# Projecting keys and values and taking the first block's maxima in one stage

## The diff under test

The projection moves into the block that projects the queries, and the first block's maxima are taken in the same loop: while chunk c is scored from `k_out` in SBUF, chunk c+1 is projected. K has one pair of PSUM banks. ScalarE casts all three parts out of PSUM, and between the casts TensorE subtracts the part in place with a matmul by a diagonal matrix (`less_high`, `less_mid`). V comes with its column of ones from one 144-column product and a one-row product with the bias, and ScalarE copies it out. GpSimd keeps the latest chunk in `k_last` and `v_last` and the first in `k_first`, which were loaded from HBM. The queries are stored part by part, and the first block's 256 columns are loaded apart from the rest. K and V still go to HBM for the later stages, which begin at stage 1 and are as before but for the loads and set-up work of GpSimd, which now begin with stage 1. `scores_one`, the maxima's reduction and their closing are moved out into functions and unchanged.

```diff
@@ load and store (SyncE)
-                    sp.wait_ge(q_written, 2 * (len(Q_PARTS) + 1) * 16)
-                    sp.dma_start(q_all[:, :, :], q_dram).then_inc(q_loaded, 16)
-                    each_chunk(sp, n, body)
...
+                    sp.dma_start(q_all[:, :, 0:QB], q_dram[:, :, 0:QB]).then_inc(q_first_in, 16)
+                    sp.dma_start(q_all[:, :, QB:S], q_dram[:, :, QB:S]).then_inc(q_loaded, 16)
+
+                    def store(c, s):
+                        sp.wait_ge(k_ready, c * 2 + 2)
+                        sp.sem_inc(sp_passed2, 1)
+                        sp.dma_start(k_dram[bass.ds(c, 1)].rearrange("c r p k -> (c r) (p k)"), k_out[:, s, :]
+                                     ).then_inc(kv_written[s], 16)
...
+                    def body(c, s):
+                        sp.wait_ge(masked, c + 1)
+                        sp.sem_inc(sp_passed2, 1)
+                        sp.wait_ge(v_in_psum, c + 1)
+                        sp.sem_inc(sp_passed2, 1)
+                        load_chunk(sp, c + 2, s)
+                        store(c + 1, 1 - s)
+
+                    each_chunk(sp, m, body)
+                    sp.wait_ge(max_rows_ready, 1)
+                    store_maxima(sp, 0, 0)
@@ GpSimd
+                    def body(c, s):
+                        pool.wait_ge(k_in_psum, c * 2 + 2)
+                        pool.sem_inc(pool_passed, 1)
+                        prepare(c + 2, s, (c - s) * 24 + 96)
+                        keep(c + 1, 1 - s)
@@ ScalarE
-                        nc.scalar.copy(flat(k_high, s), kbanks(s)).then_inc(high_ready, 1)
-                        load_chunk(act, c + 2, s)
-
-                        act.wait_ge(k_ready, c + 1)
-                        for b in range(2):
-                            act.wait_ge(rest_ready, c * 2 + (b + 5))
-                            nc.scalar.copy(flat(k_mid, s)[:, b, :], flat(k_rest, s)[:, b, :]).then_inc(mid_ready, 1)
...
+                    def split(c, s, free):
+
+                        for b in range(2):
+                            act.wait_ge(k_in_psum, c * 2 + (b + 1))
+                            act.sem_inc(act_passed, 1)
+                            nc.scalar.copy(k_high[:, b, :], kbank(b)).then_inc(high_ready, 1)
+                        for b in range(2):
+                            act.wait_ge(rest_in_psum, c * 2 + (b + 1))
+                            act.sem_inc(act_passed, 1)
+                            nc.scalar.copy(k_mid[:, b, :], kbank(b)).then_inc(mid_ready, 1)
+                        act.wait_ge(v_in_psum, c + 1)
+                        act.sem_inc(act_passed, 1)
+                        free()
+                        nc.scalar.copy(vv[:, s, :, :].rearrange("k h d -> k (h d)"), ps[0:KC, VB, 0:H * (DK + 1)]
+                                       ).then_inc(v_ready, 1)
+                        for b in range(2):
+                            act.wait_ge(low_in_psum, c * 2 + (b + 1))
+                            act.sem_inc(act_passed, 1)
+                            nc.scalar.copy(k_out[:, s, 4 * KC * b:4 * KC * b + 4 * KC], kbank(b)).then_inc(k_ready, 1)
@@ TensorE
+                    def project(c, s, b):
+                        for i in range(4):
+                            bank = ps[:, KB0 + b, KC * i:KC * i + KC]
+                            nc.tensor.matmul(bank, wk[:, 4 * b + i, :], ctx_m[:, s, :], start=i == 0, stop=False,
+                                             skip_group_check=True)
+                            last = nc.tensor.matmul(bank, bk[:, 4 * b + i, :], rows_m[:, s, :], start=False, stop=True,
+                                                    skip_group_check=True)
+                        last.then_inc(k_in_psum, 1)
+
+                    def less_the_high(c, b):
+                        pe.wait_ge(high_ready, c * 2 + (b + 1))
+                        nc.tensor.matmul(kbank(b), less_high[:, :], k_high[:, b, :], start=False, stop=True,
+                                         skip_group_check=True).then_inc(rest_in_psum, 1)
...
+                    def project_v(s):
+                        bank = ps[0:KC, VB, 0:H * (DK + 1)]
+                        nc.tensor.matmul(bank, ctx_in[:, s, :], wv9[:, :, :].rearrange("p h d -> p (h d)"),
+                                         start=True, stop=False)
+                        nc.tensor.matmul(bank, valid[0:1, s, :], bv9[0:1, :, :].rearrange("p h d -> p (h d)"),
+                                         start=False, stop=True).then_inc(v_in_psum, 1)
...
+                    pe.wait_ge(q_first_in, 16)
 
                     def body(c, s):
...
+                        pe.wait_ge(k_ready, c * 2 + 2)
+                        pe.wait_ge(masked, c + 2)
+                        scores_one(pe, c, k_tile, 0, 0)
+                        project(c + 1, 1 - s, 0)
+                        scores_one(pe, c, k_tile, 1, 0)
+                        project(c + 1, 1 - s, 1)
+                        less_the_high(c + 1, 0)
+                        scores_one(pe, c, k_tile, 2, 0)
+                        less_the_high(c + 1, 1)
+                        less_the_mid(c + 1, 0)
                         pe.wait_ge(v_ready, c + 1)
...
+                        project_v(1 - s)
+                        scores_one(pe, c, k_tile, 3, 0)
+                        less_the_mid(c + 1, 1)
+
+                    each_chunk(pe, m, body)
+                    pe.wait_ge(last_copied, m * 2 + 2)
+                    for g in range(NG):
+                        scores_one(pe, m, lambda r, pair: k_last[r, pair, :], g, 0)
+                    transpose_maxima(pe, 0, n)
@@ VectorE
-                            nc.vector.scalar_tensor_tensor(flat(k_rest, s)[:, b, :], flat(k_high, s)[:, b, :],
-                                                           const[:, C_KA:C_KA + 1], kbanks(s)[:, b, :],
-                                                           ALU.mult, ALU.add).then_inc(rest_ready, 1)
...
+                    n, m = counts(dve)
+                    open_stage(dve, own, 0)
+                    each_chunk(dve, m, lambda c, s: reduce_scores(dve, 0, c, s))
+                    reduce_scores(dve, 0, m, 2)
+                    close_stage(dve, own, 0)
@@ the stages after it
-                    for stage in range(NB + 1):
+                    for stage in range(1, NB + 1):
```

More of the change, by code:

```diff
@@ L238, in load_valid @@
-            def load_valid(eng, off, s):
-                eng.dma_start(valid[:, s, :], a["valid"][bass.ds(off, KC), :]).then_inc(valid_in[s], 16)
+            max_t, max_rows_ready = sem("max_t"), sem("max_rows_ready")
+            max_rows_in = [sem(f"max_rows_in{half}") for half in range(2)]
+            stage_sems = []
+            for stage in range(NB + 1):
+                names = ["k_one_in0", "k_one_in1", "kv_two_in0", "kv_two_in1", "s1_ready", "s1_free", "mx_ready",
+                         "s2_ready", "s2_free", "p_free"]
+                stage_sems.append({n: nc.alloc_semaphore(name=f"{n}_st{stage}") for n in names})
@@ new lines, in build, with store_maxima, scores_one @@
+            S1, S2, AC = 0, 4, 6
+            S1_START, P_START = 6, 6
+            def store_maxima(eng, stage, half):
+                for j in range(3):
+                    r = ROWS * half + ROW_MAX + j
+                    eng.dma_start(q_all[r:r + 1, :, QB * stage:QB * stage + QB],
+                                  neg_p[NP * half:NP * half + NP, j, :]).then_inc(max_rows_in[half], 16)
+            def scores_one(pe, c, k_tile, g, stage, heads=range(2)):
+                z, q1 = stage_sems[stage], QB * stage
+                if 0 in heads:
+                    pe.wait_ge(z["s1_free"], c * 4 + (g + S1_START - 1))
+                for jj in heads:
+                    for qt in range(QT):
+                        q, col = q1 + P * qt, KC * (2 * jj + qt)
+                        for half in range(2):
+                            r = slice(ROWS * half, ROWS * half + ROWS)
+                            last = nc.tensor.matmul(ps[:, S1 + 2 * (g % 2) + half, col:col + KC],
+                                                    q_all[r, 2 * g + jj, q:q + P], k_tile(r, 2 * g + jj),
+                                                    start=True, stop=True)
+                if 1 in heads:
+                    last.then_inc(z["s1_ready"], 1)
@@ new lines, in open_stage, with reduce_scores @@
+            def open_stage(dve, own, stage):
+                own(nc.vector.memset(run_max[:, :, :], -3.0e38))
+                dve.sem_inc(stage_sems[stage]["mx_ready"], 1)
+                dve.sem_inc(stage_sems[stage]["s1_free"], S1_START)
+            def reduce_scores(dve, stage, c, s):
+                z = stage_sems[stage]
+                for g in range(NG):
+                    dve.wait_ge(z["s1_ready"], c * 4 + (g + 1))
+                    b = S1 + 2 * (g % 2)
+                    nc.vector.tensor_reduce(
+                        mx[:, s, :, 2 * g:2 * g + 2, :].rearrange("p a n t -> p a (n t)"),
```

(162 more changed lines are left out.)

252 lines of the change are left out of this document (73 added, 179 removed).

## The program it belongs to

```python
def _L0_xattn_ref(query, key, value, mask, Wq, bq, Wk, bk, Wv, bv, Wo, bo):
    def _proj(x, W, b):
        y = jnp.einsum('bsd,ed->bse', x, W) + b
        return y.reshape(x.shape[0], -1, H, DK).transpose(0, 2, 1, 3)
    q = _proj(query, Wq, bq)
    k = _proj(key, Wk, bk)
    v = _proj(value, Wv, bv)
    scores = jnp.einsum('bhqd,bhkd->bhqk', q, k) / np.sqrt(DK)
    m = mask[:, None, :, :]
    scores = jnp.where(m == 0, jnp.float32(-1000000000.0), scores)
    p = jax.nn.softmax(scores, axis=-1)
    x = jnp.einsum('bhqk,bhkd->bhqd', p, v)
    ...
x = x + jnp.tanh(g_xattn[0]) * _L0_xattn_ref(_layernorm(x, axis=-1), ctx_1024, ctx_1024, mask_Bx1xS2_ik0, ...)
x = x + jnp.tanh(g_ffn[0]) * _L0_ffn_ref(_layernorm(x, axis=-1), ...)
```

## Where the time went without the edit

| | |
|---|---|
| median of three runs | 817.3 us |
| the profiled execution | 817.09 us, span 815.3 us |
| mean granted TensorE clock | 0.881 |
| TensorE matmul busy | 628.4 us (77%) |
| VectorE busy | 504.0 us (62%) |
| ScalarE busy | 377.9 us (46%) |
| projection, first cast to last subtraction | 45.83 to 103.8 us |
| first block's maxima, first to last reduction | 108.91 to 163.28 us |

### Profiler output for the unedited kernel

One profiled execution on the slowest core, in us unless ns is written; L12 is line 12 of the kernel. 1 busy time (PEld: TensorE's weight loads), 2 busy tenths in 40 slices (PEclk: granted clock), 3 DMA queues, 4 the chain that ended last, 5 costly groups with the idle time before them and its releaser, 6 DMA issues. The chain is left out here.

```text
span 815.3 us, 16937 instructions
## 1 busy us (share of the span) xinstructions
PE 628.4 (77%) x5274; PEld 396.3 (49%) x5274; DVE 504.0 (62%) x825; ACT 377.9 (46%) x871; POOL 264.5 (32%) x248
## 2 busy tenths in 40 slices
PE   2085633469989979987776597899998768999995
PEld 1075522234434434442224465555554746888884
DVE  5135577967867867870004767777776345666665
ACT  1123300027657656766872122556654134666663
POOL 6023154000000000000000436544544017888883
PEclk9577855569989989999998599899999968999999
DMA  3643256123223213311221100000000006555540
GB/s 93 123 139 86 56 123 150 38 61 115 87 60 89 87 32 106 98 59 51 66 73 29 36 1 1 1 1 2 1 1 1 1 25 229 179 176 176 179 138 27
DMA packets 48756, 61.06 MB, mean 75 GB/s; under 512 B 14605, under 2 KB 42415, under 8 KB 48580
## 3 DMA queue, kind: packets, MB, share of 16 engines
q1 hardware_dynamic: 44132, 56.42, 23.0%
q0 software_dynamic: 1696, 2.74, 1.6%
q10 hardware_dynamic: 2880, 1.29, 0.9%
HBM read 54.27 MB, written 6.06 MB: 74 GB/s over the span
## 5 line engine op out<-in xcount | busy, mean ns | idle before, releaser
L838 ACT ACTIVATE probs<-ps 126x512 f32<-126x512 f32 x320 | 171.9, 596 | 150.6 <-PE ps L740 148.9
L876 DVE TENSOR_REDUCE mx<-ps 128x8 f32<-128x1008 f32 x160 | 187.6, 1204 | 47.4 <-PE ps L727 46.7
L749 PE MATMUL ps<-probs,v_two 126*9 126x256 f32 x1152 | 89.6, 383 | 12.9 <-ACT probs L838 12.9
L727 PE MATMUL ps<-k_one,q_all 64*128 64x126 bf16 x1152 | 73.5, 240 | 30.0 <-DVE mx L876 20.4
L740 PE MATMUL ps<-q_all,k_two 64*126 64x256 bf16 x576 | 86.9, 292 | 11.1 <-DMA v_two<-v_scratch 4.0
L1577 POOL TENSOR_TENSOR scaled<-silu,c_rows 128x512 f32<-128x512 f32 x64 | 82.7, 1294 | 37.0 <-ACT silu L1540 19.0
L1217 ACT ACTIVATE pw<-ps,neg_m 128x256 f32<-128x256 f32 x128 | 59.0, 474 | 48.9 <-DVE neg_m L1257 48.9
L1242 POOL TENSOR_TENSOR pn<-pw,recips 128x1024 f32<-128x1024 f32 x32 | 60.6, 1894 | 64.9 <-DVE recips L1271 64.9
L594 POOL DMA_DIRECT2D q_all<-neg_p x12 | 6.1, 519 | 232.2 <-DVE neg_p L899 232.2
L727 PEld LDWEIGHTS ps<-k_one,q_all 64*128 64x128 bf16 x1152 | 44.0, 103 | 65.2 <-DVE mx L876 44.9
L740 PEld LDWEIGHTS ps<-q_all,k_two 64*126 64x126 bf16 x576 | 45.1, 131 | 59.8 <-issue 28.4
(11 more groups left out here) (221 smaller groups left out, 1109.2 us busy)
## 6 DMA issues: line engine op xcount, KB each, us to landing
c_rows<-expert_weight_scratch SPq DMA_DIRECT2D x32, 512.0 KB, 4.0
k_one<-k_scratch SPq DMA_DIRECT2D x36, 252.0 KB, 2.6
k_two<-k_scratch SPq DMA_DIRECT2D x36, 252.0 KB
w_raw<-in_W_up SPq DMA_DIRECT2D x32, 128.0 KB, 3.0
v_two<-v_scratch SPq DMA_DIRECT2D x36, 70.9 KB
k_scratch<-k_out SPq DMA_DIRECT2D x10, 252.0 KB
q_all<-q_scratch SPq DMA_DIRECT2D x1, 2048.0 KB, 8.3
w_raw<-in_W_down SPq DMA_DIRECT2D x32, 64.0 KB, 3.2
```

The lines of the kernel that those rows point to most:

```text
L727: last = nc.tensor.matmul(ps[:, S1 + 2 * (g % 2) + half, col:col + KC], q_all[r, 2 * g + jj, q:q + P], k_tile(r, 2 * g + jj), start=True, ...
L749: last = nc.tensor.matmul(ps[32 * j:32 * j + DK + 1, AC + g // 2, QB * (g % 2):QB * (g % 2) + QB], v_tile(head_of(g, j // 2, j % 2)), prob ...
L838: nc.scalar.activation(probs[:, g % 2, 2 * b:2 * b + 2, :].rearrange("k h q -> k (h q)"), ps[0:KC, s2_bank(stage, 2 * g + b), :], ACT.Exp) ...
L876: nc.vector.tensor_reduce(mx[:, s, :, 2 * g:2 * g + 2, :].rearrange("p a n t -> p a (n t)"), ps[:, b:b + 2, 0:4 * KC].rearrange("p b (n k) ...
```

## Expected

A chain through TensorE and ScalarE of about 8 us per chunk was to bound the joint loop. The next stage at about 137 us instead of 175.8, 38 us won less 4 given back, made 784 us, range 768 to 808.

## On the chip

The edit saved 2.7% of the run time.

The kernel takes 794.11 us (median of four runs, 792.53 to 799.76) against 817.12 (median of four): a ratio of 0.9731, 95% interval 0.9665 to 0.9796. That is 23 us less. The profiled execution has a span of 792.5 us where it was 815.3.

What follows compares the result with a forecast made beforehand.

Steps and rivals of the forecast that it cites:

- the mechanism: First block: the barrier, K's trip through HBM and VectorE's subtractions go, leaving a chain through TensorE and ScalarE per chunk.
- the shared loop: Projecting and scoring in the first block: one slow chunk of 13 us and eight of 8.3.
- what is given back: Second block's stage: 4 of the 38 us lost to the loads and GpSimd work that now fall into it.
- The start of the loop: Queries stored and first block loaded by 38 us, with the first chunk's keys done by 35.
- The chain that sets a pass: Each chunk of the joint loop: 6 us of chain plus 1.5 to 2 waiting for last casts, about 8 us.
- The clock in the loop: Joint loop: TensorE busy three quarters of the time, so the higher clock for most chunks; one slow chunk of 13 us.
- The step to the next stage: After the loop: maxima 6, negation and stores 7, barrier 2, first loads and scores 5; about 137 us where it was 175.8.
- The other side: Joint loop: gaps keep every chunk at the low clock, nine take 13 us, 824 us in all; chance slower 0.07.

## Looking back

### Why the prediction was right in kind and too large in size

Forecast were 784 us, from 768 to 808, and faster with a chance of 0.85. Measured were 794.1. The direction and the mechanism were right, and two terms of the sum were too small, the shared loop and what is given back: 38 us were to be won up to the next stage and 4 given back, and the profiles show 34.4 and 11.6.

**The main cause.** The change saves 37.6 us up to the point where the first block's maxima are complete (163.60 to 126.00 us), from two sources of like size. K's first cast comes 18.0 us earlier (45.83 to 27.84): its first product starts 15.9 us earlier (40.82 to 24.93), as the projection no longer waits behind the queries' stores and a barrier, and the cast waits for half of a chunk's products instead of all. And from that cast to the last maximum 98.2 us pass instead of 117.8, as projecting and scoring share a loop.

Two runs split the gain, though not at the same line. The kernel before, with the queries' stores moved behind the barrier and nothing else, cast K 10.9 us earlier and took 807.7 us against 819.1 on the same chip; by its ratio of 0.9888 that is 9.2 us. The changed kernel, with its first projection held until the queries are loaded, took 804.4 against 819.1 (0.9829): 14.0 us, from the shared loop and from the 6.8 us by which K's first cast was still ahead. The sum, 23.2, is what the whole change gives within the intervals (22.0 by its ratio of 0.9731). An estimate for the shared loop alone is 8 us: the 14.0, less 6.8 us of start at the rate of the first run, where 9.2 of 10.9 reached the end. No run has the shared loop with none of the earlier start.

**The start of the loop: right.** Forecast was the first scored chunk at 38 us, waiting for the queries and not for K. It began at 36.4, released by the load of the queries.

**The chain that sets a pass: right, at the high clock.** Forecast were 8 us from scores, products, subtractions and V on TensorE and the last casts on ScalarE, with VectorE's 4.9 us hidden. Undisturbed passes take 8.0 us, and TensorE waits 1.3 us in each for ScalarE's last cast.

**The clock in the loop: mis-sized.** Only the first of nine passes was to run at the low clock. It took 10.1 us (36.44 to 46.49), and three of the eight behind it were long as well, 9.8 to 11.5 us from one copy of V to the next; the granted clock was 0.70 in the two longest, where the pass behind the first had 0.99. From the first scored chunk to the last chunk's first reduction 84.7 us pass where 79.4 were summed; part of that is the last chunk's scores, which start at 120.50 behind GpSimd's copies of K and V, 1.7 us after ScalarE's last cast, a term that the sum lacked. What holds the clock down is shown: with six matmuls that nobody reads in the 1.3 us wait of each pass, all eight passes behind the first took 8.0 to 8.4 us, the loop's granted clock was 0.96 instead of 0.86, and the first block's maxima were negated, which ends the loop's stage, at 120.9 us instead of 126.7. In four profiles with the waits left open, three to five of these eight passes took 9.5 us or more. The Trainium skill's page "TensorE: Matmul & The Clock Gate", section "A second HAM failure mode: psum-queue depth-cycling", describes a kernel whose short TensorE pauses between groups of matmuls let the clock swing between its two levels; by that rule, some passes are to be slowed by the low clock here, and the trace agrees, with pauses of 1.3 us and passes of 8.0 and of 9.8 to 11.5 us.

**The step to the next stage: nearly right.** Forecast were 137 us for the full swing of the next stage; it was 141.5, of which the loop accounts for most and the barrier with the first loads for the rest.

**What is given back: the step that failed.** Four microseconds were allowed, from no row, for GpSimd's weight loads and set-up work, which now fall into the next stage. 11.6 came back (34.4 us ahead at that stage's first reduction, 22.8 at the end), in three parts.

The stage's first two chunks lose 7.4 (20.4 us against 12.9): TensorE waited 5.45 us at once for the second chunk's values, which SyncE had asked for 12.7 us before. That the loads cause some 6 of the 7.4 is shown twice: moved into the middle of the stage, they let its first two chunks take 14.2 us, and a chunk in the middle took 11.4 instead of 6.1; moved forward into the joint loop, they let the two chunks take 14.4, and the loop ended 11.3 us later. The 1.3 to 1.5 us that stay without the loads came at a granted clock of 0.77, where the kernel before had 0.92. The kernel took 0.9789 and 0.9767 of the kernel before in these two cases (797.3 and 800.4 us), the changed kernel 0.9731 and, beside the first of them, 0.9776 (796.4 us), so there was nothing to win by these two moves: in all three places the 2.7 MB compete with chunk loads that are soon needed. The kernel before issued the same loads during its first block's maxima, where TensorE once waited 4.95 us for a chunk's keys and VectorE had a gap of 3.70 us. So part of the 7.4 may be a cost moved and not a new one; no run has that kernel without the loads. The Trainium skill says in "DMA: Bandwidth & Descriptors", section "Issuing engines are not separate DMA queues", that transfers started by SyncE and by GpSimd run on the same 16 DMA engines and interleave. The trace agrees: SyncE's loads of one chunk are late while GpSimd's run, with the DMA engines 0.70 busy.

The second part, 2.4 us, is one wait at the end of that stage: TensorE stood 3.38 us ahead of the transposes of the second block's maxima, and 1.01 in the kernel before. Between the third chunk and that point the stage took the same (42.1 and 42.3 us). The third part, 1.7 us, lies behind the second negation. There the changed kernel has one such wait, at the end of the fourth stage (3.38 us), and the kernel before one at the end of the third (3.31 us). What lets it come is not shown, and the 1.7 us were not taken apart: the two profiles of the changed kernel and the one of before lie within 1.7 us of each other from the second negation to the end.

**The other side** did not come about: the low clock in every pass was to end the stage 4 us later than before, for 824 us in all. Its sum does not come out, as nine passes of 13 us in place of 79.4 end it at 175 us, no later than the 175.8 of the kernel before, which makes some 820. The long passes here took 9.8 to 11.5 us and were fewer than half. No pass behind the first ran at the low clock throughout, so the price of 13 us was not seen.

### What to carry to other kernels

Before merging two stages, look at what the first of them waits for at its start: here some 16 of 37.6 us came from starting ahead of a barrier and a queue of stores, and moving the stores alone gave 9.2 us, where the whole change gave 22. Where a loop is a chain through TensorE and another engine, read the clock with the wait: a pause of 1.3 us in a pass of 8 cost 1.8 to 3.5 us in some of the passes, more than itself. And ask of every stage that is taken away what else ran in its slack, since its transfers will fall on the next one.

### What was not expected of the hardware

The granted clock was 0.86 in a loop in which TensorE's pause at the end of a pass was 1.3 to 1.4 us, or 1.7 to 1.8 where GpSimd's rows came late. Adding matmuls that do nothing useful made the loop faster: it ended 5.8 us earlier. And a wait of 3.4 us stood ahead of TensorE's transposes of the maxima at the end of the changed kernel's second stage, for which the profile names nothing that was waited for; the kernel before waited 1.0 us there. It changes place: it stands at the end of the second and the fourth stage in the changed kernel, and of the third alone in the kernel before (3.3 us). What it is stays open.
